# Global attention with the softmax weights as stationary operand and 65-column values moving

**Trace summary.** One profiled execution on the slowest core, in us unless ns is written; L12 is line 12 of the kernel. 1 busy time (PEld: TensorE's weight loads), 2 busy tenths in 40 slices (PEclk: granted clock), 3 DMA queues, 4 the chain that ended last, 5 costly groups with the idle time before them and its releaser, 6 DMA issues.

```text
span 3503.2 us, 57274 instructions
## 1 busy us (share of the span) xinstructions
PE 3046.4 (87%) x19008; PEld 1922.9 (55%) x19136; DVE 2048.8 (58%) x3792; ACT 2006.7 (57%) x4973; POOL 762.1 (22%) x652
## 2 busy tenths in 40 slices
PE   6788999888888899988888889998898888999888
PEld 4564555556555555555655555555565555555555
DVE  6565555556655555555665555555567555555555
ACT  5564555556556455555665545555566555555655
POOL 3221111223322111122342211112234221101322
PEclk9998999899889899988998999998899999999889
DMA  2000011000000011000000000100000001110000
GB/s 99 1 1 25 25 29 31 2 1 2 30 1 1 25 32 28 26 1 1 1 30 1 1 29 28 32 23 1 1 1 30 1 1 31 32 32 17 1 1 7
DMA packets 45861, 57.99 MB, mean 17 GB/s; under 512 B 13776, under 2 KB 34896, under 8 KB 45392
## 3 DMA queue, kind: packets, MB, share of 16 engines
q1 hardware_dynamic: 45648, 55.21, 5.2%
HBM read 53.09 MB, written 2.10 MB: 16 GB/s over the span
## 4 chain that ended last, share of the span: by engine, by line
PE 62%; DVE 14%; ACT 13%; issue 9%; POOL 1%; DVEq 0%; ACTq 0%; DMA 0%; SPq 0%
PE psum L546 12%; PE psum L501 5%; ACT psum L676 5%; PE psum L399 4%; PE psum L368 4%; PE psum L527 3%; PE psum L529 3%; PE psum L383 3%; PE psum L315 3%; PE psum L341 3%; PE psum L449 3%; PE psum L456 2%; PE psum L294 2%; PE psum L450 2%; PE psum L317 2%
## 5 line engine op out<-in xcount | busy, mean ns | idle before, releaser
L745 ACT ACTIVATE aprobs<-psum,acol 128x512 f32<-128x512 f32 (+3 forms) x768 | 442.7, 581 | 577.5 <-PE psum L532 385.4
L546 PE MATMUL psum<-aprobs,v 128*128 128x512 f32 (+3 forms) x1536 | 662.9, 513 | 41.7 <-ACT aprobs L745 41.3
L1008 DVE CUSTOM_DVE_ANT_0 junk<-psum,arow 128x128 f32<-128x128 f32 (+7 forms) x512 | 387.5, 758 | 461.2 <-PE psum L503 460.9
L244 POOL TENSOR_TENSOR rot<-rot,tsin 128x512 f32<-128x512 f32 x256 | 327.9, 1281 | 888.6 <-DVE tsin L869 888.6
L527 PE MATMUL psum<-aqq,akk 128*128 128x512 f32 (+3 forms) x768 | 482.4, 628 | 0.0
L272 POOL TENSOR_TENSOR aqm<-aqq,ones 64x512 fp32r<-64x512 f32 x128 | 162.3, 1268 | 1428.7 <-DVE aqq L981 1428.7
L676 ACT ACTIVATE psum<-psum,negm 128x128 f32<-128x128 f32 x1024 | 355.6, 361 | 99.5 <-DVE negm L880 99.2
L253 POOL TENSOR_TENSOR rot<-rot,rn 128x512 f32<-128x512 f32 x256 | 261.9, 1044 | 218.8 <-ACT rn L661 218.4
L546 PEld LDWEIGHTS psum<-aprobs,v 128*128 128x128 f32 x1536 | 241.9, 195 | 82.7 <-ACT aprobs L745 49.8
L501 PE MATMUL psum<-akk,aqq 128*128 128x512 f32 (+3 forms) x768 | 250.3, 382 | 41.4 <-DVE mz L1008 32.7
L399 PE MATMUL psum<-pt,vw 64*128 64x128 f32 x2048 | 262.9, 279 | 11.7 <-issue 11.7
(11 more groups left out here) (119 smaller groups left out, 5994.4 us busy)
## 6 DMA issues: line engine op xcount, KB each, us to landing
arow<-a_rows SPq DMA_DIRECT2D x64, 512.0 KB, 4.3
awq<-a_proj SPq DMA_DIRECT2D x64, 64.5 KB, 1.9
xn<-xt SPq DMA_DIRECT2D x5, 512.0 KB, 3.3
tab<-tables SPq DMA_DIRECT2D x2, 1024.0 KB, 8.3
awv<-a_val SPq DMA_DIRECT2D x32, 64.0 KB, 1.9
abv<-a_bv SPq DMA_DIRECT2D x32, 64.0 KB, 3.4
awo<-a_out SPq DMA_DIRECT2D x32, 64.0 KB, 1.8
out<-x SPq DMA_DIRECT2D x4, 512.0 KB, 4.1
```

The costliest lines, as they stand in the source:

```text
L244: nc.gpsimd.tensor_tensor(r, r, tsin[:, i, :], ALU.add).then_inc((addq_done, addk_done)[i], 1)
L546: mm(psum[:, 6 + b, q0 - b * HALF:HALF], v[j][:, kb, :], aprobs[:, c % 3, 0:qn], start=(kb == 0), stop=end, skip_group_check=True).then_in ...
L745: fn(aprobs[:, c % 3, 0:qn], psum[:, 4 + c % 2, 0:qn], ACT.Exp, bias=acol[:, j, kb:kb + 1], scale=D ** -0.5).then_inc(ap_done, 1)
L1008: nc.vector.tensor_tensor_reduce(junk[:, n % 2, 0:kn], psum[:, bank:bank + 2, :].rearrange("p a c -> p (a c)")[:, 0:kn] if n >= 4 else psu ...
```

**Old kernel.**

| | before |
|---|---|
| median of 3 runs | 3508.96 us (3505.41 to 3509.1) |
| the profiled execution | 3505.04 us, its span 3503.2 us |
| TensorE products busy | 3046.4 us (87%) |
| TensorE weight loads busy | 1922.9 us (55%) |
| VectorE busy | 2048.8 us (58%) |
| ScalarE busy | 2006.7 us (57%) |
| GpSimd busy | 762.1 us (22%) |
| chain that ended last | PE 62%, DVE 14%, ACT 13%, issue 9% |
| one pair of heads, 474.70 to 520.25 us | 45.55 us, PE busy 43.42, DVE 26.29, ACT 26.53 |

**Task.**

```python
def _L0_attn_ref(X, W_qkv, b_qkv, W_out, b_out):
    B, L, E, H, D = (4, 256, 128, 16, 64)
    ...
    qkv = X @ W_qkv + b_qkv
    qkv = qkv.reshape(b, l, H, 3, D)
    Q, K, V = (qkv[..., 0, :], qkv[..., 1, :], qkv[..., 2, :])
    scale = D ** 0.5
    alibi = alibi_matrix(l, H, causal=True)
    scores = jnp.einsum('bqhd,bkhd->bhqk', Q, K) / scale + alibi
    weights = jax.nn.softmax(scores, axis=-1)
    attn = jnp.einsum('bhqk,bkhd->bqhd', weights, V)
    attn = attn.reshape(b, l, H * D)
    return attn @ W_out + b_out
...
x = x + 0.5 * _L0_ffn_ref(_layernorm(x, axis=-1), ...)
x = x + _L0_attn_ref(_layernorm(x, axis=-1), L0_attn_W_qkv, L0_attn_b_qkv, L0_attn_W_out, L0_attn_b_out)
x = x + 0.5 * _L0_ffn_ref(_layernorm(x, axis=-1), ...)
```

**Patch.** The roles in the weighted sum are exchanged: a block of 128 keys by 128 queries of softmax weights becomes the stationary operand, and 65 columns move, the head's 64 values and one of ones. The result has the queries on the partitions, with the denominator in column 65; VectorE takes its reciprocal and multiplies, and ScalarE's logarithm and exponential of the denominators go. A pair's result then has to be turned back: eight transposes on TensorE and two copies on ScalarE. The turn, the output projection and its addition move from the end of the pair into chunks 2 to 5 of the next pair's first head; the next pair's values move into chunks 2 and 3 of the second head, for which the values get two buffers; the loops are unrolled to pairs of pairs with the first and last outside. The output weights are loaded behind both heads' rows.

```diff
-        v = [sb(f"v{j}", [P, NB, P]) for j in range(2)]
+        v = sb("v", [P, 2, NB, 2, D + 1])
...
-            rsum = fs("rsum", [P, 2, HALF])
+            asums = fs("asums", [P, 2, 4])
+            otok = fs("otok", [P, NB, P])
...
 (TensorE)
-                def values(it):
-
-                    pe.wait_ge(awv_in, it * 32 + 32)
-                    for n in range(NB):
-                        last = mm(psum[:, 6 + n // 4, (n % 4) * P:(n % 4 + 1) * P], h[:, n * P:(n + 1) * P],
+                def values(it, b, bank, first=False):
+
+                    if b == 0:
+                        pe.wait_ge(awv_in, it * 32 + 32)
+                    if not first:
+                        pe.wait_ge(alo_done, it * 4 + 1 + b)
+                    for n in range(4):
+                        last = mm(psum[:, bank, n * P:(n + 1) * P], h[:, (4 * b + n) * P:(4 * b + n + 1) * P],
                                   awv[:, :], start=True, stop=True)
                     last.then_inc(av_done, 1)
...
-                def weighted(g, j, c, it):
+                def weighted(g, j, c, it, buf):
 
                     b, kb, q0 = CHUNKS[c]
                     qn = (b + 1) * HALF - q0
                     pe.wait_ge(ap_done, g * NCH + c + 1)
-                    if kb == 0 and j:
-                        pe.wait_ge(aon_done, g * 2 - 1 + b)
+                    if kb == 0:
+                        pe.wait_ge(aon_done[b], g)
                     if c == 0 and not j:
                         pe.wait_ge(avcopy_done, it * 2 + 2)
-                    end = c + 1 == NCH or CHUNKS[c + 1][0] != b
-                    mm(psum[:, 6 + b, q0 - b * HALF:HALF], v[j][:, kb, :], aprobs[:, c % 3, 0:qn],
-                       start=(kb == 0), stop=end, skip_group_check=True).then_inc(apv_done, 1)
-
-                def pair(it, last):
+                    for n in range(q0 // P, 4 * b + 4):
+                        last = mm(psum[:, 6 + b, (n % 4) * (D + 1):(n % 4 + 1) * (D + 1)],
+                                  aprobs[:, c % 3, n * P - q0:(n + 1) * P - q0], v[:, buf, kb, j, :],
+                                  start=(kb == 0 and n == 4 * b), stop=(kb == n), skip_group_check=True)
+                    last.then_inc(apv_done, 1)
+
+                def turned_outputs(it, b, more):
+
+                    pe.wait_ge(aon_done[b], it * 2 + 2)
+                    if more:
+                        pe.wait_ge(alo_done, it * 4 + 7 + b)
+                    elif b:
+                        pe.wait_ge(arow_done, it * 4 + 4)
+                    for n in range(4):
+                        last = nc.tensor.transpose(psum[:, 1 - b, n * P:(n + 1) * P], otok[:, 4 * b + n, :],
+                                                   ident[:, :])
+                    last.then_inc(atr_done, 1)
+
+                def output(it, b):
+
+                    if b == 0:
+                        pe.wait_ge(awo_in, it * 16 + 16)
+                    pe.wait_ge(atc_done, it * 2 + b + 1)
+                    mm(psum[:, 1 - b, :], awo[:, :], ot[:, half(b)], start=True, stop=True).then_inc(awo_done, 1)
+
+                def pair(it, buf, first=False, last=False):
 
                     for j in range(2):
...
-                                turn_maxima(g + 1, 1 - j, 0)
+                                turn_maxima(g + 1, 1 - j, 0, it)
+                            if not j and not first and c in (2, 3):
+                                turned_outputs(it - 1, c - 2, True)
+                            if not j and not first and c in (4, 5):
+                                output(it - 1, c - 4)
+                            if j and not last and c in (2, 3):
+                                values(it + 1, c - 2, 3 - c)
...
-                    pe.wait_ge(aon_done, it * 4 + 4)
-                    if not last:
-                        values(it + 1)
-
-                    pe.wait_ge(awo_in, it * 16 + 16)
-                    for b in range(2):
-                        mm(psum[:, 2 + b, :], awo[:, :], ot[:, half(b)], start=True, stop=True).then_inc(awo_done, 1)
...
 (ScalarE)
-                def log_weights(g, j, b):
-                    end = max(c for c in range(NCH) if CHUNKS[c][0] == b) + 1
-                    log_sums(j, b, apv_done, g * NCH + end, asln_done)
-
-                def exp_weights(g, j, b):
-                    exp_sums(j, b, asln_done, g * 2 + b + 1, ars_done)
-
-                def pair(it, last):
+                def turned_outputs(it, b):
+                    act.wait_ge(atr_done, it * 2 + b + 1)
+                    fn(ot[:, half(b)], psum[:, 1 - b, :], ACT.Copy).then_inc(atc_done, 1)
+
+                def pair(it, first=False, last=False):
...
                         for c in range(NCH):
-                            if c == NCH - 1:
-                                log_weights(g, j, 1)
-                                if more:
-                                    maxima(g + 1, 1 - j, 1)
-                                exp_weights(g, j, 1)
+                            if more and c == NCH - 1:
+                                maxima(g + 1, 1 - j, 1)
                             if c + 2 < NCH:
                                 weights(g, j, c + 2, it)
                             elif more:
                                 weights(g + 1, 1 - j, c + 2 - NCH, it + j)
-                            if c == 5:
-                                log_weights(g, j, 0)
-                                exp_weights(g, j, 0)
+                            if not j and not first and c in (2, 3):
+                                turned_outputs(it - 1, c - 2)
...
 (VectorE)
+                def normalised_outputs(g, j, b, it):
+                    end = max(c for c in range(NCH) if CHUNKS[c][0] == b) + 1
+                    by = psum[:, 6 + b, 0:4 * (D + 1)].rearrange("p (n d) -> p n d", d=D + 1)
+                    dve.wait_ge(apv_done, g * NCH + end)
+                    nc.vector.reciprocal(asums[:, b, :], by[:, :, D]).then_inc(ars_done, 1)
+                    dve.wait_ge(ars_done, g * 2 + b + 1)
+                    dve.wait_ge(atr_done, it * 2)
+                    tt(otok[:, 4 * b:4 * b + 4, rows(j)], by[:, :, 0:D],
+                       asums[:, b, :].unsqueeze(2).broadcast_to([P, 4, D]), ALU.mult).then_inc(aon_done[b], 1)
...
-                def pair(it, last):
+                def pair(it, buf, first=False, last=False):
                     for j in range(2):
                         g = it * 2 + j
-                        if not (last and j):
-                            for n in range(NB):
+                        more = not (last and j)
+                        for n in range(NB):
+                            if more:
                                 row_maximum(g + 1, 1 - j, n, it + j)
-                                if n == 4:
-                                    normalise(j, 0, ars_done, g * 2 + 1, aon_done)
-                        else:
-                            normalise(j, 0, ars_done, g * 2 + 1, aon_done)
-                        normalise(j, 1, ars_done, g * 2 + 2, aon_done)
+                            if not j and not first and n in (2, 3):
+                                added_output(it - 1, n - 2)
+                            if j and not last and n in (1, 2):
+                                biased_values(it + 1, n - 1, 2 - n, 1 - buf)
+                            if n == 4:
+                                normalised_outputs(g, j, 0, it)
+                        normalised_outputs(g, j, 1, it)
```

More of the change, by code:

```diff
@@ L155, in program @@
         (aqk_done, aqh_done, akh_done, alo_done, aqm_done, av_done, avcopy_done, asmax_done, amax_done, arowt_done,
-         arow_done, ast_done, ap_done, apv_done, asln_done, ars_done, aon_done, awo_done, abias_done,
+         arow_done, ast_done, ap_done, apv_done, ars_done, atr_done, atc_done, awo_done, abias_done,
          att_done) = map(sem, (
              "aqk_done", "aqh_done", "akh_done", "alo_done", "aqm_done", "av_done", "avcopy_done", "asmax_done",
-             "amax_done", "arowt_done", "arow_done", "ast_done", "ap_done", "apv_done", "asln_done", "ars_done",
-             "aon_done", "awo_done", "abias_done", "att_done"))
+             "amax_done", "arowt_done", "arow_done", "ast_done", "ap_done", "apv_done", "ars_done", "atr_done",
+             "atc_done", "awo_done", "abias_done", "att_done"))
+        aon_done = [sem(f"aon_done{b}") for b in range(2)]
         block = ctx.enter_context(nc.Block())
@@ L209, in pair @@
                         sp.dma_start(arow[:, j, :], a_rows[p * 2 + j].broadcast_to([P, T])).then_inc(arow_in[j], 16)
[L210 to L213, removed]
                         if not first:
@@ L216, in pair @@
                         sp.dma_start(acol[:, j, :], a_cols[p * 2 + j]).then_inc(acol_in[j], 16)
+                    if not first:
+                        sp.wait_ge(awo_done, it * 2)
+                    sp.dma_start(awo[:, :], a_out[p]).then_inc(awo_in, 16)
```

(77 more changed lines are left out.)

**Outcome.** The edit cost 1.2% of the run time.

The changed kernel took 3549.18 us (median, 3546.87 to 3550.22) against 3507.26 us for the kernel before in the runs beside it: ratio 1.0119, 95% interval 1.0101 to 1.0136. It is 42 us slower.

A forecast was written before the change was run, and what follows sets the result against it. TensorE was taken to set the pace in attention. Per pair, 1.5 us saved against 0.9 us of transposes and 0 to 1.6 us of loads, over 32 pairs 20 us faster to 45 us slower: 3519 us, range 3450 to 3565 us.

The forecast's parts named there:

- What a block costs: Weighted sums of a head: 72 instructions, each bringing 128 stationary columns, 7.7 to 8.5 us; nothing gained, up to 0.8 us lost.
- The transposes: Eight transposes on TensorE that turn a pair's output add about 0.9 us a pair.
- The ends of heads: Boundaries of heads, without ScalarE's logarithm and exponential: 0.9 us given back each; about 1.5 us saved a pair with lost waits.
- The sum for a pair: One pair of heads in attention: 1.5 us saved against added transposes and loads, 0.6 us saved to 1.0 us lost.
- The step that failed: Attention as a whole: one pair's sum taken over 32 pairs, 20 us faster to 45 us slower.
- dearer blocks: Weighted sums: loads of 128 stationary columns, about 110 ns each, add 0 to 1.6 us a pair.
- load time that would no longer hide behind long streams: Weighted sums: some load time no longer hidden behind long streams, given no size of its own.
- slower: Whole kernel: slower than before, chance 0.52, against faster 0.35 and within 0.2% 0.13.
- The strongest other way: Weighted sums: 128-column loads follow each other in some 65 ns, blocks under 5 us a head, kernel near 3370 us; no chance given.
- The move of values and output into the next heads: Pair's end: 3.6 us of values and output only moved, out of a time when ScalarE copies keys anyway.

**Why the prediction had the right direction and missed the cause.**

The main cause of the measured 42 us is TensorE's clock at the start of each of the four attentions. The work before the first weighted sums leaves TensorE waiting for VectorE's row maxima, and the granted clock is at 0.5 of 2.4 GHz, that is 1.2 GHz, when these sums begin. With the 512-column products of the kernel before it was back at full rate about one microsecond later. With the products of 65 columns it stayed at 1.2 GHz for another 34 us (a low stretch of 51.2 us instead of 17.1 us), though products were on record as busy for 31.00 of 31 us. The first pair with the work before it took 81.3 us instead of 65.2 us. The proof is the run that moved 128 columns instead of 65 in the first pair of each sequence and left the number of products and loads, the waits and the order as they were (only the places of the results in PSUM followed the width): low stretch 13.7 to 17.1 us, first pair 66.5 us, the whole kernel 3495.74 us, 53 us under the changed kernel.

Point by point:

- **What a block costs.** The prediction said that halving the columns would gain nothing, because each instruction brings 128 new stationary columns at about 110 ns: 7.7 to 8.5 us a head. That is right at full clock: eight instructions took 0.87 us to the next product, so 72 take 7.8 us. Moving 128 columns in place of 65 left the eight at 0.87 us, which shows that the moving columns are not what is paid for. The Trainium skill's page "TensorE: Matmul & The Clock Gate", section "LDWEIGHTS (loading the stationary operand)", puts a load in nanoseconds at its columns over 1.2, by which I estimate 107 ns for 128; the distance of 109 ns between instructions agrees at full clock. At 1.2 GHz it was twice that: the eight took 1.72 us, 215 ns each.
- **The transposes.** Forecast at 0.9 us a pair; four took 0.44 us to the start of the next product (402.68 to 403.12), so 0.88 us a pair.
- **The ends of heads.** Forecast 0.9 us less at the end of a pair's first head and, to reach its 1.5 us a pair, about 0.6 us at the end of the second. From the turned maxima to the third weighted sum the first was 5.20 us instead of 6.12 us, as forecast. The second was 5.20 us instead of 5.18 us without the moved work; only a later wait of 0.28 us was gone. So this term was too large by about 0.3 us a pair.
- **The sum for a pair.** Forecast between 0.6 us saved and 1.0 us lost. A middle pair took 45.23 us instead of 45.58 us, 0.35 us saved, near what the measured terms give (0.92 + 0.28 - 0.88 = 0.32 us). With the clock back at the start, the first and the last pair of the first sequence together took 105.9 us instead of 107.9 us, which the prediction did not count. So the change is a small gain where the clock is full: with 128 columns moving in the first pairs the kernel ran at 0.9958 of the time before.
- **The step that failed.** The sum multiplied one steady pair by 32 and took the clock of the steady state for all of them. The first pair of a sequence is not like the others: it begins at the low clock, and whether it leaves it was not asked. That term was absent, 14.8 us in the first attention (81.3 us against 66.5 us), and it turned a gain of 12 to 14 us into a loss of 42 us. The 10 us by which the prediction called the kernel slower stood on dearer blocks and on load time that would no longer hide behind long streams, and neither was found: the middle pairs got shorter. So "slower" was right for a reason that was not the real one, and that the time fell into the range was luck.
- **The strongest other way**, blocks at 65 ns an instruction and the kernel near 3370 us, did not come: 109 ns were measured. Its time was also worked out too high: 72 instructions of 65 ns are 4.7 us a head, 3.0 us less than before, and with the prediction's own other terms that gives about 3300 us.
- **The move of values and output into the next heads**, which the prediction priced at nothing, did not matter for the whole: with the old roles put back and the move kept the kernel took 3508.57 us, ratio 0.9998.

What in the 65-column products keeps the clock down is shown only so far: the width of the moving operand decided it, with the number of instructions and loads the same. The share of time with a product in progress on record is no guide, since it was 100% while the clock was low. The clock rose in all four attentions of the changed kernel only while the four 512-column projections of the first head's end ran (from 328.77 us; full clock at 331.1 us). The Trainium skill's page "TensorE: Matmul & The Clock Gate", in "Part 1: The HAM clock gate (the "warmup" mystery)", says that the throttled state is the default and that activity releases the throttle; the kernel before fits that, and the changed one shows that a product on record as busy need not do it. Widths other than 65, 128 and 512 were not tried, nor was the reason why the later pairs keep the full clock with the same 65 columns.

**What to carry to other kernels.**

When an operand that streamed is made stationary, price the change by the instructions that each bring 128 stationary columns (0.109 us each here) and not by the columns that move: with 65 moving columns a block took as long as with 128. Before multiplying a steady iteration by its count, look at the granted clock of the first one: if it starts low, thin products can hold it low, and moving columns that nobody reads can be a cheap remedy (53 us here, for operand slices that were already in place). And read a loss that sits in one iteration as a question of state, not of work.

**What the runs showed of the hardware that was not expected.**

- More time on record as busy does not mean a higher granted clock: from 300 to 331 us it was 1.00 with products busy for 29.57 us in the kernel before, and 0.50 with 31.00 us in the changed one.
- The dip repeats: 51.2 us in all four attentions of the changed kernel, 13.7 or 17.1 us in the runs with wide products or with the old roles.
- Once at full clock, the 65-column pairs keep it: 1.00 over 271.4 us.
- fp32 products of 65 and of 128 moving columns cost the same 0.87 us for eight when each brings 128 stationary columns; at the low clock eight of 65 took 1.72 us.
